# Convolution with a spectral constant term: tap phases folded into the mixing weights, one narrow matmul per row frequency, and a re-layout by DMAs inside SBUF

## The edit

- The 3-tap kernel is multiplied once, by GpSimd at the start, with the phases of the taps, which gives a weight block `wk` of 128x64 for each of the 16 row frequencies.
- The column transform gives real and imaginary parts on separate partitions: for each row frequency four matmuls with 64 stationary columns and 32 moving ones, where before there was one with 128 stationary and 32 moving.
- The mixing is 16 matmuls with 32 stationary and 64 moving columns into one PSUM bank; the four mixing matmuls, their four ScalarE copies and the summing over taps are gone.
- VectorE copies the bank to SBUF as before, and 16 DMAs inside SBUF bring it into the layout that `rows_inverse` reads.
- Three filler matmuls (`keep_busy(3, wide[1])`) behind the column transform are gone.

```diff
-    out["dft"] = np.stack([e.real, e.imag], -1).reshape(H, 2 * TRUNC).astype(f32)
-    out["dft2"] = np.concatenate(2 * [out["dft"].reshape(C, 4 * TRUNC)], 0)
-
-    r = np.zeros((2, K0, TRUNC, 4, 2, 4, TRUNC, 2))
-    for rih in range(2):
-        for a in range(K0):
-            for kx in range(TRUNC):
-                for riw in range(2):
-                    z = (1j ** (rih + riw)) * np.exp(-1j * th * a * kx)
-                    for q in range(4):
-                        r[rih, a, kx, q, riw, q, kx, 0] = z.real
-                        r[rih, a, kx, q, riw, q, kx, 1] = z.imag
-    out["taps"] = r.reshape(2 * K0, P, P).transpose(1, 0, 2).reshape(P, 2 * K0 * P).astype(f32)
+    dft = np.stack([e.real, e.imag], -1).reshape(H, 2 * TRUNC).astype(f32)
+    out["dft2"] = np.concatenate(2 * [dft.reshape(C, 4 * TRUNC)], 0)
+
+    by_slot = e.reshape(H, 4, 4).transpose(0, 2, 1)
+    one = np.stack([by_slot.real, by_slot.imag], 1).reshape(H, 2 * TRUNC)
+    two = np.stack([-by_slot.imag, by_slot.real], 1).reshape(H, 2 * TRUNC)
+    out["dft3"] = np.concatenate([one, two, -one], 1).astype(f32)
+
+    phase = np.exp(-1j * th * np.arange(K0)[:, None] * kk[None, :])
+    out["phase"] = np.stack([np.repeat(phase.real[None, :, :], C, 0),
+                             np.repeat(phase.imag[None, (1, 2, 0), :], C, 0)]).reshape(P, K0 * TRUNC).astype(f32)
...
+    g = g.reshape(8, 4, 4, 4, 2, H).transpose(0, 1, 3, 4, 2, 5)
...
-        u_t = xp[:, 16 * W:20 * W].rearrange("p (q kx n) -> p q kx n", q=4, n=8)
-        y_t = xp[:, 0:12 * W].rearrange("p (q n) -> p q n", q=4)
+        u_t = xp[:, 16 * W:20 * W].rearrange("p (k m) -> p k m", m=2 * TRUNC)
+        z_raw = xp[:, 0:4 * C]
         z_t = px[1][:, 0:4 * C]
         xh += [u2[:, 4 * W * r:4 * W * r + 4 * W].rearrange("p (c v w) -> p c v w", v=2, w=W) for r in range(8)]
         ident, ident16 = sb("ident", [P, P]), sb("ident16", [P, P], f16)
         gmean, fwd, inv = sb("gmean", [P, P]), sb("fwd", [P, PX]), sb("inv", [P, 2 * KEPT], f16)
         dft2 = sb("dft2", [P, 4 * TRUNC])
-        dft, taps, rows = sb("dft", [P, 2 * TRUNC]), sb("taps", [P, 2 * K0, P]), sb("rows", [P, 8, H])
+        dft3, phase, rows = sb("dft3", [P, 6 * TRUNC]), sb("phase", [P, K0, TRUNC]), sb("rows", [P, 8, H])
+        wk = sb("wk", [P, TRUNC, C])
+        wk_part = u3[:, 0:TRUNC * C].rearrange("p (k o) -> p k o", o=C)
...
-        MIXED_AFTER = [3, 6, 9, 12]
+        MIXED_AFTER = 3
+        Z_DMAS = 16
...
+        def by_column_rank(eng, it, u):
+
+            eng.wait_ge(z_out, upto(it, u, 1, 1))
+            row = 20 * W
+            for km in range(4):
+                for kg in range(4):
+                    src = bass.AP(tensor=xp[:, :].tensor, offset=(4 * km + kg) * row, ap=[[16 * row, 8], [C, 4], [1, C]])
+                    dst = bass.AP(tensor=xp[:, :].tensor, offset=32 * km * row + 12 * W + C * kg, ap=[[row, 32], [1, C]])
+                    eng.dma_start(dst, src).then_inc(z_done, 16)
...
-                        sp.wait_ge(z_full, upto(it, u, 1))
+                        sp.wait_ge(z_done, upto(it, u, 16 * Z_DMAS))
...
+                    if not first and chunk == 4:
+                        by_column_rank(sp, it, u)
...
+            pool.wait_ge(phase_in, 16 * 2)
+            w_of = [w[:, C * a:C * a + C].unsqueeze(1).to_broadcast([P, TRUNC, C]) for a in range(K0)]
+            at = [phase[:, a, :].unsqueeze(2).to_broadcast([P, TRUNC, C]) for a in range(K0)]
+            pool.tensor_tensor(wk[:, :, :], w_of[0], at[0], ALU.mult).then_inc(wk_step, 1)
+            for a in range(1, K0):
+                if a > 1:
+                    pool.wait_ge(wk_step, 2 * a - 1)
+                pool.tensor_tensor(wk_part, w_of[a], at[a], ALU.mult).then_inc(wk_step, 1)
+                pool.wait_ge(wk_step, 2 * a)
+                pool.tensor_tensor(wk[:, :, :], wk[:, :, :], wk_part, ALU.add).then_inc(wk_step, 1)
...
-                link(dve.tensor_copy(z_t, wide[3][:, 0:4 * C]))
-                dve.tensor_tensor(z_t[0:1, 0:C], z_t[0:1, 0:C], brow[:, :], ALU.add).then_inc(z_done, 1)
+                link(dve.tensor_copy(z_raw, wide[3][:, 0:4 * C]))
+                dve.tensor_tensor(z_raw[0:1, 0:C], z_raw[0:1, 0:C], brow[:, :], ALU.add).then_inc(z_out, 1)
...
-                act.copy(u_t, wide[0].rearrange("p (kx q n) -> p q kx n", q=4, n=8)).then_inc(uu_out, 1)
+                act.copy(u_t, wide[0].rearrange("p (k m) -> p k m", m=2 * TRUNC)).then_inc(uu_out, 1)
...
-            def mixed(it, u, q):
-                act.wait_ge(y_full, upto(it, u, 4, q + 1))
-                act.copy(y_t[:, q, :], wide[q][:, 0:2 * K0 * C]).then_inc(y_done, 1)
...
-            for q in range(4):
-                mixed(0, 0, q)
+            by_column_rank(act, 0, 0)
...
-                for kx in part:
-                    ins = pe.matmul(wide[0][:, 32 * kx:32 * kx + 32], b_t[:, 2 * kx:2 * kx + 2, :].rearrange("p k c -> p (k c)"),
-                                    dft[:, :], start=True, stop=True)
+                for k in part:
+                    for ri in range(2):
+                        for h in range(2):
+                            ins = pe.matmul(wide[0][C * h:C * h + C, 2 * TRUNC * k:2 * TRUNC * k + 2 * TRUNC], b_t[:, 2 * k + ri, :],
+                                            dft3[:, 2 * TRUNC * (h + ri):2 * TRUNC * (h + ri) + 2 * TRUNC],
+                                            start=(ri == 0), stop=(ri == 1))
                 if part[-1] == TRUNC - 1:
                     ins.then_inc(uu_full, 1)
 
-            def mix(it, u, groups):
-
-                for q in groups:
-                    if q == 0:
-                        pe.wait_ge(uu_done, upto(it, u, 2, 2))
-                    pe.matmul(wide[q][:, 0:2 * K0 * C], u_t[:, q, :, :].rearrange("p kx n -> p (kx n)"), wm[:, :],
-                              start=True, stop=True).then_inc(y_full, 1)
-
-            def sum_taps(it, u):
-                pe.wait_ge(y_done, upto(it, u, 4, 4))
-                for n in range(2 * K0):
-                    ins = pe.matmul(wide[3][:, 0:4 * C].rearrange("p (q o) -> p q o", o=C), taps[:, n, :],
-                                    y_t[:, :, C * n:C * n + C], start=(n == 0), stop=(n == 2 * K0 - 1))
+            def mix(it, u):
+
+                pe.wait_ge(uu_done, upto(it, u, 2, 2))
+                for k in range(TRUNC):
+                    f, cg = k // 4, k % 4
+                    ins = pe.matmul(wide[3][2 * TRUNC * cg:2 * TRUNC * cg + 2 * TRUNC, C * f:C * f + C], u_t[:, k, :], wk[:, k, :],
+                                    start=True, stop=True)
                 ins.then_inc(z_full, 1)
 
             def rows_inverse(it, u):
 
-                pe.wait_ge(z_done, upto(it, u, 1, 1))
+                pe.wait_ge(z_done, upto(it, u, 16 * Z_DMAS, 16 * Z_DMAS))
...
-                        pe.wait_ge(z_done, upto(it, u + 1, 1, 1))
+                        pe.wait_ge(z_out, upto(it, u + 1, 1, 1))
...
-                    if more and grp == 0 and n in MIXED_AFTER:
-                        if n == MIXED_AFTER[0]:
-
-                            for done in (fw_even, fw_odd_upper, fw_odd_lower):
-                                pe.wait_ge(done, upto(it, u, FW_ALL // 2, FW_FILLS))
-                        q = MIXED_AFTER.index(n)
-                        mix(it, u + 1, range(q, q + 1))
-                if more:
-                    if grp == 0:
-                        sum_taps(it, u + 1)
-                    else:
-                        rows_inverse(it, u + 1)
+                    if more and grp == 0 and n == MIXED_AFTER:
+
+                        for done in (fw_even, fw_odd_upper, fw_odd_lower):
+                            pe.wait_ge(done, upto(it, u, FW_ALL // 2, FW_FILLS))
+                        mix(it, u + 1)
+                if more and grp:
+                    rows_inverse(it, u + 1)
...
-                keep_busy(3, wide[1])
```

More of the change, by code:

```diff
@@ L145, in constants, with conv_preact_kernel @@
     return out
-def conv_preact_kernel(nc, x, p_w, q_w, cw, w_mix, conv_b, bias, c_ident, c_ident16, c_gmean, c_fwd,
-                       c_inv, c_dft, c_dft2, c_taps, c_rows, c_cols, out):
+def conv_preact_kernel(nc, x, p_w, q_w, cw, conv_b, bias, c_ident, c_ident16, c_gmean, c_fwd,
+                       c_inv, c_dft2, c_dft3, c_phase, c_rows, c_cols, out):
     f32, f16 = mybir.dt.float32, mybir.dt.float16
@@ L201, in conv_preact_kernel @@
         dft2 = sb("dft2", [P, 4 * TRUNC])
-        dft, taps, rows = sb("dft", [P, 2 * TRUNC]), sb("taps", [P, 2 * K0, P]), sb("rows", [P, 8, H])
+        dft3, phase, rows = sb("dft3", [P, 6 * TRUNC]), sb("phase", [P, K0, TRUNC]), sb("rows", [P, 8, H])
+        wk = sb("wk", [P, TRUNC, C])
+        wk_part = u3[:, 0:TRUNC * C].rearrange("p (k o) -> p k o", o=C)
         cols = sb("cols", [P, W], f16)
-        w, ws, wm = sb("w", [P, 3 * C]), sb("ws", [P, 3 * C]), sb("wm", [P, 2 * K0 * C])
+        w, ws = sb("w", [P, 3 * C]), sb("ws", [P, 3 * C])
```

(40 more changed lines are left out.)

## What the kernel has to compute

```python
# layer 0: v = _gn(x)
w2d = jnp.broadcast_to(conv_w[..., None], conv_w.shape + (K,))      # 3x3, equal along the last axis
conv_out = lax.conv_general_dilated(v, w2d, ..., padding=[(pad, pad), (pad, pad)], ...) + conv_b
x_fft = jnp.fft.fftn(v, axes=(2, 3))[..., :TRUNC, :TRUNC]           # TRUNC = 16
k_fft = jnp.fft.fftn(w_pad, axes=(2, 3))[..., :TRUNC, :TRUNC]
out_fft = jnp.einsum('bcxy,kcxy->bkxy', x_fft, k_fft)
x = x + jnp.fft.ifftn(out_fft, s=(H, W), axes=(2, 3)).real + conv_out + bias
# layer 1: _gn(x), cut into overlapping 10x10 tiles, transformed, mixed over channels per
# frequency, transformed back, the inner 8x8 of each tile kept, and added to x
```

## Baseline

| | us |
|---|---|
| time, median of 3 runs | 2595.34 |
| lowest, highest | 2573.27, 2605.55 |
| the profiled execution's own time | 2592.12 |
| its span | 2590.3 |
| TensorE busy | 2425.9 (94%) |
| VectorE busy | 1790.0 (69%) |
| ScalarE busy | 1262.3 (49%) |
| GpSimd busy | 706.8 (27%) |

### Profiler output for the unedited kernel

How to read it: one execution, slowest core, us unless ns; L and a number is a source line. 1 busy time by engine, 2 the same in 40 slices (tenths; PEclk the granted TensorE clock), 3 DMA queues, 4 the chain that set the end, 5 groups by cost and what they waited for, 6 DMA issues and landing times.

```text
span 2590.3 us, 65600 instructions
## 1 busy us (share of the span) xinstructions
PE 2425.9 (94%) x27876; PEld 1972.0 (76%) x27876; DVE 1790.0 (69%) x3219; ACT 1262.3 (49%) x2194; POOL 706.8 (27%) x952
## 2 busy tenths in 40 slices
PE   1899999999999999999999999999999999999987
PEld 1497786968869597795978869698795978869686
DVE  2386776867767676676867857677776867758655
ACT  1255463644635455354644636456363644636444
POOL 3515132041511315122141411415132141320410
PEclk8899999999999999999999999999999999999989
DMA  9606336071451805427062450805427063360402
GB/s 261 190 2 178 85 94 168 14 213 37 115 147 41 222 2 149 113 63 200 14 196 54 115 148 28 225 11 154 108 71 192 14 180 70 103 160 14 119 1 66
DMA packets 221702, 280.79 MB, mean 108 GB/s; under 512 B 15588, under 2 KB 212708, under 8 KB 212964
## 3 DMA queue, kind: packets, MB, share of 16 engines
q1 hardware_dynamic: 219680, 275.05, 39.3%
q10 hardware_dynamic: 1732, 1.54, 0.2%
HBM read 209.42 MB, written 67.11 MB: 107 GB/s over the span
## 4 chain that ended last, share of the span: by engine, by line
PE 78%; DVE 13%; ACT 3%; issue 3%; SPq 2%; DMA 0%; DVEq 0%; ACTq 0%
PE pw L1036 15%; PE pw L1055 14%; PE ps L962 9%; PE ps L1023 7%; PE ps L1107 7%; DVE u L631 6%; PE ps L968 5%; PE ps L1080 4%; DVE s_x L619 4%; PE ps L978 3%; PE pw L881 3%; PE pw L946 2%; PE pw L918 2%; PE pw L902 2%; PE pw L912 1%
## 5 line engine op out<-in xcount | busy, mean ns | idle before, releaser
L1036 PE MATMUL pw<-fwd,xp 100*128 100x100 f32 x4096 | 556.8, 283 | 11.0 <-DVE s_x L619 5.7
L419 POOL TENSOR_TENSOR pairs<-s_x 128x504 f32<-128x504 f32 (+1 forms) x272 | 279.4, 1027 | 1049.1 <-DMA s_x<-in_x_dram 836.5
L1036 PEld LDWEIGHTS pw<-fwd,xp 100*128 100x128 f32 x4096 | 522.3, 200 | 22.8 <-DVE s_x L619 10.0
L619 DVE COPY s_x<-pw 64x400 f32<-64x400 f32 x768 | 439.6, 572 | 136.1 <-PE pw L1036 127.2
L771 ACT COPY xp<-ps 100x512 f32<-100x512 f32 x512 | 297.8, 585 | 295.9 <-PE ps L1023 294.9
L1055 PE MATMUL pw<-wf,s_x 128*128 128x128 f32 x3200 | 395.1, 279 | 8.6 <-issue 8.6
L1055 PEld LDWEIGHTS pw<-wf,s_x 128*128 128x128 f32 x3200 | 371.2, 192 | 12.0 <-issue 11.2
L799 ACT COPY u<-pw 128x512 f32<-128x512 f32 (+1 forms) x416 | 235.2, 569 | 281.3 <-PE pw L1055 281.3
L567 DVE TENSOR_TENSOR xr<-ps,xr 128x512 f32<-128x512 f32 x256 | 172.0, 682 | 269.2 <-PE ps L978 269.2
L631 DVE TENSOR_TENSOR u<-ps,u 100x512 f16<-100x512 f32 x512 | 313.3, 682 | 47.4 <-ACT u L810 44.5
L1023 PE MATMUL ps<-ident,s_x 128*100 128x128 f32 x2048 | 329.5, 290 | 11.7 <-DVE s_x L600 11.7
(11 more groups left out here) (82 smaller groups left out, 2495.1 us busy)
## 6 DMA issues: line engine op xcount, KB each, us to landing
xr<-in_x_dram SPq DMA_DIRECT2D x64, 1024.0 KB, 16.2
out_dram<-xr SPq DMA_DIRECT2D x64, 1024.0 KB, 10.2
s_x<-in_x_dram SPq DMA_DIRECT2D x496, 128.0 KB, 3.0
xp<-in_x_dram SPq DMA_DIRECT2D x128, 256.0 KB, 5.2
u<-in_x_dram SPq DMA_DIRECT2D x128, 256.0 KB, 5.2
wf<-in_p_w_dram SPq DMA_DIRECT2D x1, 3200.0 KB, 12.4
xr<-in_q_w_dram SPq DMA_DIRECT2D x1, 3200.0 KB, 19.5
s_x<-in_x_dram SPq DMA_DIRECT2D x16, 96.0 KB, 2.5
```

What stands on the lines that cost most here:

```text
L419: pool.tensor_tensor(two[:, :, 1:W - 1], dst[:, :, 0:W - 2], dst[:, :, 2:W], ALU.add).then_inc(pool_step, 1)
L619: ins = dve.tensor_copy(dst, src[:, v])
L1036: ins = pe.matmul(pw[(m // 2) % 2][:, m % 2, PX * j:PX * j + PX], px[m % 2][0:PX, P * j:P * j + P], fwd[0:PX, :], start=True, stop=True)
```

## Forecast, written ahead of the run

TensorE was taken to bound both changed places; 2 to 2.9 us dearer, 1.6 us cheaper and 0.5 us of clock gave about +1 us an image, 15 to 20 us in all: 2612 us, range 2560 to 2670.

## Timing with the edit

The kernel now needs 3.9% more time.

The changed kernel takes 2694.95 us (median of 4 runs, 2677.83 to 2700.59), the kernel before 2597.7 us over the same comparison. The ratio is 1.0387, with a 95% interval of 1.035 to 1.0425: slower by 3.9%, about 97 us. In the profiled executions one image inside the loop takes 162.5 us from one column transform to the next, where it took 156.2. The profiled execution has a span of 2698.8 us at a mean granted clock of 0.948; before it was 2590.3 us at 0.963.

A forecast was written before the change was run, and what follows sets the result against it.

The forecast's parts named there:

- The DMAs "cost nothing": Re-layout DMAs inside SBUF: some 25 us until their data is wanted, so no cost except once at the start.
- 3 us once at the start: First image: the only cost counted for the new DMAs, 3 us, paid once.
- The column transform "gets dearer": Column transform on TensorE: 128 records instead of 32, paced by weight loads, grows from 4.1 to 8.3 us an image.
- three delays in this stage: Column transform: two statistics matmuls held back 0.5 and 1.0 us, first transposes 1.2 to 1.4; together 2 to 2.9.
- Mixing "gets cheaper": Mixing: narrow records replace wide matmuls and tap sum; VectorE's subtractions then bound it, products start 1.6 us earlier per image.
- The clock, "I count 0.5 us": Behind the column transform: narrow matmuls without filler could lengthen the 6 us at clock 0.50, costing 0.5 us.
- The way to the other side: Column transform: small loads overlap, it stays at 4 us, saving 3 us an image: 2550 us; faster by over 2%: 0.12.

## Review

### Why the prediction was wrong: a queue that it counted as free

**The main cause.** The change is slower because its 16 re-layout DMAs per image are issued by SyncE at 0.64 us each, 10.25 us in a row, in a queue that had no time to spare there. Without these DMAs (the spectral term is then in the wrong order, the other work is the same) the changed kernel took 2529.4 us instead of 2695.0; the kernel before with 16 such DMAs and nothing else took 2730.5 us instead of 2589.9; with four DMAs of the same packets in place of 16 the changed kernel took 2583.1 us.

**The DMAs "cost nothing".** This is the step that failed. The prediction asked how long the data may take to land (some 25 us until it is wanted) and found room. The room was there: TensorE waited for this data in the first image alone. It did not ask how long the queue that issues is held, and what stands behind in it. The trace of the kernel before had the answer: SyncE issued 26 loads of row pairs in 18.31 us at this place, one every 0.70 us, and then the next loads and the stores. Behind the new DMAs the last of these loads came 9 us later, and with the loads the pair sums of GpSimd, their additions on VectorE, the results that VectorE adds in order behind these, and TensorE, which waited 67.1 us for them. The Trainium skill says in "DMA: Bandwidth & Descriptors", "Issuing engines are not separate DMA queues", that the sequencer's time to initiate a DMA "is usually small relative to the DMA itself". Here it was not small: the issue of an 8 KB DMA held the queue for 0.59 us, and the last DMA of a batch had landed 1.69 us after its issue began.

In these runs a microsecond of held queue cost about a microsecond of the kernel: 10.25 us of issues per image made an image inside the loop 9.6 us longer in the changed kernel and 9.5 us longer in the kernel before, and 2.54 us made it 3.1 us longer. That is what this queue, with no pause in it, gave; it is no rule for one with room. The "3 us once at the start" was too small as well: from the first issue to the landing of the last DMA it took 11.3 us there, with nothing to cover it.

**Where the 166 us of the DMAs went.** The wait for VectorE's results takes 67 us; the gaps of TensorE that no wait explains grew from 25 to 64 us, which is 39 us. The wait of the first image takes 19 us, of which some 12 us are the DMAs and the rest one small addition on VectorE that happened to be slow in that execution. That is 125 us. The rest fits the clock: the granted clock times the span leaves 140 us ungranted with the DMAs (0.052 x 2698.8) and 58 us without (0.023 x 2529.9), an upper bound of 82 us for this term, since part of it falls in idle time. It fell behind the new pauses: 29 of TensorE's 31 gaps of over 2 us inside the loop have a stretch at the lower level right behind them, with 89 us ungranted, against 4 of 6 gaps and 15 us without the DMAs. One such place is a stretch of 8 us with a mean granted clock of 0.58, most of it at 1.2 and the rest at 2.4 GHz, right behind a gap of 6.58 us. Putting the DMAs behind all loads only exchanged the waits: TensorE then waited 73 us for the DMAs, and the time was 2685.1 us.

**The column transform "gets dearer", 4.1 to 8.3 us.** Wrong by the whole term, and it was this term that made the prediction point to a slower kernel; that the kernel did become slower has another cause. The prediction priced each record by the weight load of a 64-column matmul elsewhere, 0.065 us. Here a record took 0.036 us, so that four times as many records held TensorE for 73.4 us instead of 70.0. The slower price came from a group in which each load stood ahead of a matmul of 512 columns; it was no bound for loads that follow each other into alternating halves of the array. This agrees with the Trainium skill, "TensorEngine Tiling (Array Packing)", "Key Properties", by which different tiles can load weights and multiply in parallel. No run here sent all these matmuls into the same half, so that this is the reason is argued and not shown. Two of the three delays in this stage, for which the prediction had counted 2 to 2.9 us an image, shrank to 0.2 us, and the third is gone: the pieces of the chain ahead of the statistics matmuls went from 0.51 to 0.59 us and from 0.92 to 1.05 us, and the last piece ended 1.3 us before the first transposes could start. The prediction's own terms for this stage (0.5, 1.0 and 1.2 to 1.4 us) also add up to 2.7 to 2.9 us and not to "2 to 2.9"; with them its sum would have been some 10 us higher, which changes nothing in the outcome.

**Mixing "gets cheaper", 1.6 us an image.** Right in direction, half in size. From VectorE's first subtraction to the start of the products it took 11.04 us before and 7.97 us after, 3.1 us less. The prediction let VectorE pace this stage, and that was right; its size was wrong. It multiplied the 0.70 us that one subtraction is recorded with, but they start 0.60 us apart, as 16 of them in 9.67 us in the trace of the kernel before could have told. TensorE's 12 fills that wait for them took 7.21 us, 0.60 us each. ScalarE, which reads each bank first, is not the pace: its first four copies start 0.48 us apart, and only then does it fall back to 0.60. The mixing matmuls themselves took 0.68 us an image, for which the prediction had 1.2.

**The clock, "I count 0.5 us" of loss.** It had the wrong sign at that place. Before, the clock was at 0.50 for 6 us behind the column transform, and it was low there in all 15 images of the loop (56 us ungranted). In the changed kernel the corresponding 6.4 us have 1.00, although the filler was gone, and it was low there in 6 images (17 us). The loss of clock moved to the places behind the new gaps. Which part of the change lifted the clock behind the column transform was not varied.

**The way to the other side.** The prediction named it: small loads overlap, the column transform stays at 4 us, 3 us an image gained, 2550 us. That is what TensorE's side of the change does. With the DMAs left out the kernel takes 2529.4 us, 60 us less than before. Of these, 46 us are the mixing inside the loop (3.1 x 15), and 8 us the mixing of the first image, which nothing covers (10.5 us before, 2.3 us with the change). The 6 us that are left fit the clock, up to 38 us (96 us ungranted before, 58 us without the DMAs), less 13 us more of waiting for the first gathers of tiles and 6 us more of unexplained gaps. The saving was real, and 166 us of held queue stood against it.

**What stays open.** Why TensorE's unexplained gaps grow is settled in part. They came with the DMAs in both programs of TensorE (58 us in the kernel before with the DMAs, 55 to 64 us in the changed kernel with 16, 50 us with four, 25 us without), so that the longer program is not their main cause. With four DMAs of the same packets they had already grown by 26 us; whether through the 2.54 us in the queue or through the packets is not separated. What ends them is in the traces: over all six kernels there are 83 such gaps of more than 0.8 us, and each ends 1.2 to 1.7 us after a packet of 16 KB on the instruction queue has been moved. So TensorE waited for its instructions there, as far as the traces tell. The gaps are also longer the later the stores of 1 MB come: in one image of each kernel that was looked at closely, the two stores were issued 10.5 us ahead of the coefficient transposes before, 9.5 us without the DMAs, 7.3 us with four and 6.1 us with 16, and the gap behind was none, 1.9, 3.2 and 6.6 us; over all kernels the 52 gaps that began less than 9.5 us behind the issue of a store average 4.1 us, and the 29 that began 9.5 to 13 us behind it 2.0 us. That the stores hold up the instruction packets would fit this; no run moved the stores alone, so it is argued and not shown.

### What to carry to other kernels

A DMA has two prices: the time until its data lands, and the time for which it holds the queue that issues it. Before adding DMAs, look at the timeline of that queue: if the issues there follow each other without a pause, each new one delays all that stand behind it, and what counts there is the number of DMAs: here 128 packets held the queue no longer than 32. When a load is late, follow it through the engines that work in order, since unrelated work behind its consumer is late too.

Price a matmul by a group that runs the same way, back to back and into the same parts of the array, and a stream of instructions by the time from one start to the next and not by the length of one record. And split a change into the part that saves and the part that pays: here the first alone was worth 2.3%, and the second alone cost 5.3% in the kernel before.

### What the runs showed of the hardware

- The issue of a DMA inside SBUF took 0.592 us on SyncE and 0.600 us on ScalarE (medians) for 32 packets of 256 bytes, and 0.602 and 0.616 us for 128 of them, 0.64 us from one to the next. Two stores of 1 MB were issued in 1.15 us. The last of an image's 16 DMAs landed 1.7 us after its issue began in 13 of 16 images.
- 32-bit matmuls with 64 stationary and 32 moving columns, into alternating halves of the array, took 0.036 us per record, where those with 128 stationary columns took 0.137 us. With 32 stationary and 64 moving columns in four column groups it was 0.021 us (10.9 us for 512 records).
- Subtractions of 100x512 elements on VectorE, one operand in PSUM, started 0.60 us apart back to back (16 in 9.67 us), while each was recorded as 0.68 us.
- TensorE stood still for up to 6.6 us with all its data there, and went on 1.2 to 1.7 us after a 16 KB packet on the instruction queue had been moved, in all 83 such gaps of over 0.8 us.
